# Embedding gathers that skip clamped indices, with the slot refilled by ScalarE

## What was changed

GpSimd's gathers get a bound: an index above the last row of the last table is skipped, and its place in the slot keeps what it held. From tile 2 on, VectorE adds 1,048,576 to each index that clamps to a table's last row, which puts it above the bound. The last rows of all tables are loaded once into every partition of a new buffer (128 x 3,328 elements), and ScalarE copies that buffer over a slot's rows behind the output copy of the slot's tile. GpSimd waits for that copy before it gathers into the slot again. The gathers of tiles 0 and 1 carry the bound too, with no index above it.

```diff
+    BEYOND = 1 << 20
+        beyond = sb("beyond", [P, TILES - SLOTS, TABLES])
+        last_rows = sb("last_rows", [P, TABLES, D])
...
+            sp.dma_start(last_rows[:, :, :],
+                         bass.AP(tensor=tables.tensor, offset=(VOCAB - 1) * D,
+                                 ap=[[0, P], [VOCAB * D, TABLES], [1, D]])).then_inc(last_loaded, 16)
...
+            last_row = pool.to_reg(TABLES * VOCAB - 1)
             with pool.Fori(0, STEPS) as i:
                 for s in range(SLOTS):
 
+                    pool.wait_ge(refilled[s], i + 1)
                     pool.wait_ge(idx_ready[s], i + 1)
                     pool.sem_inc(gather_begun, 1)
                     for n in range(TABLES):
                         pool.indirect_dma_start(
                             out=rows[s][:, n, :], out_offset=None, in_=table_rows,
                             in_offset=bass.IndirectOffsetOnAxis(ap=idx[s][:, n:n + 1], axis=0),
+                            bounds_check=last_row, oob_is_err=False,
                         ).then_inc(gathered[s][n // GROUP], 16)
...
+            for s in range(SLOTS):
+                act.sem_inc(refilled[s], 1)
...
+            act.wait_ge(last_loaded, 16)
...
                     act.wait_ge(out_sb_free, SLOTS * i + s + 1)
                     act.activation(out_sb[s][:, :], out_ps[:, :], ACT.Copy).then_inc(out_copied, 1)
 
+                    act.activation(rows[s][:, :, :], last_rows[:, :, :], ACT.Copy).then_inc(refilled[s], 1)
...
+            dve.tensor_scalar(beyond[:, :, :],
+                              out_ps[:, SLOTS * TABLES:TILES * TABLES].rearrange("p (t n) -> p t n", n=TABLES),
+                              float(VOCAB - 1), float(BEYOND), ALU.is_ge, ALU.mult).then_inc(idx_step, 1)
+            dve.wait_ge(idx_step, 8)
+            dve.tensor_tensor(row_idx[:, SLOTS:TILES, :], row_idx[:, SLOTS:TILES, :], beyond[:, :, :], ALU.add)\
+                .then_inc(idx_step, 1)
+            dve.wait_ge(idx_step, 9)
             dve.memset(pairT[:, :, :], 1.0).then_inc(ones_ready, 1)
```

More of the change, by code:

```diff
@@ L46, in recommender_kernel @@
     MLP_LOADS = 5 + K1
+    BEYOND = 1 << 20
+    assert BEYOND > TABLES * VOCAB and BEYOND + TABLES * VOCAB < 1 << 24
     table_rows = tables.rearrange("t v d -> (t v) d")
@@ L106, in recommender_kernel @@
         wp_loaded = sem("wp_loaded")
+        last_loaded = sem("last_loaded")
         ident_zeroed = sem("ident_zeroed")
@@ L121, in recommender_kernel @@
         gather_begun = sem("gather_begun")
+        refilled = slot_sems("refilled")
         gathered = [[sem(f"gathered{s}_{k}") for k in range(GROUPS)] for s in range(SLOTS)]
```

## The program it belongs to

```python
N_CAT, VOCAB, D = (26, 6250, 128)      # B = 2048, MLP = [512, 256, 128], PROJ = 512
h = jax.nn.relu(dense @ W0 + b0)
h = jax.nn.relu(h @ W1 + b1)
b_mlp_out = h @ W2 + b2
emb = jax.vmap(lambda tbl, idx: tbl[idx])(emb_tables, emb_indices)
sparse = jnp.transpose(emb, (1, 0, 2))
T = jnp.concatenate([b_mlp_out[:, None, :], sparse], axis=1)
Z = jnp.einsum('bnd,bmd->bnm', T, T)
row, col = jnp.triu_indices(N, k=1)
combined = jnp.concatenate([b_mlp_out, Z[:, row, col]], axis=1)
return combined @ Wp + bp
```

## Baseline

| | |
|---|---|
| time, median of 3 runs | 544.44 us (544.42 to 546.26) |
| span of the profiled execution | 542.9 us |
| GpSimd (POOL) busy | 394.0 us, 73% |
| TensorE (PE) busy | 339.6 us, 63% |
| ScalarE (ACT) busy | 124.2 us, 23% |
| VectorE (DVE) busy | 96.2 us, 18% |
| gathers' DMA queue | 27.29 MB, 34.1% of 16 engines |

### Its profile

One profiled execution on the slowest core, in us unless ns is written; L12 is line 12 of the kernel. 1 busy time (PEld: TensorE's weight loads), 2 busy tenths in 40 slices (PEclk: granted clock), 3 DMA queues, 4 the chain that ended last, 5 costly groups with the idle time before them and its releaser, 6 DMA issues.

```text
span 542.9 us, 11498 instructions
## 1 busy us (share of the span) xinstructions
PE 339.6 (63%) x4960; PEld 212.2 (39%) x4960; DVE 96.2 (18%) x117; ACT 124.2 (23%) x182; POOL 394.0 (73%) x423
## 2 busy tenths in 40 slices
PE   2395648972697628966388745667258761787426
PEld 2263333641455314543245524244144531445213
DVE  3021111111211211211112111202012120211111
ACT  3231201412132301322113221322112221131211
POOL 4777777777777777777777777777777777777750
PEclk9767765686767756776577665978556895667857
DMA  6333433333343333434334343333434334343330
GB/s 154 67 54 54 74 56 71 52 56 70 51 72 53 72 54 50 72 52 71 54 65 61 51 72 52 72 53 57 66 55 69 52 72 53 52 72 52 72 47 19
DMA packets 17915, 33.57 MB, mean 62 GB/s; under 512 B 7788, under 2 KB 8684, under 8 KB 17882
## 3 DMA queue, kind: packets, MB, share of 16 engines
q0 software_dynamic: 13312, 27.29, 34.1%
q1 hardware_dynamic: 3191, 5.39, 2.9%
q10 hardware_dynamic: 1404, 0.79, 0.6%
HBM read 29.25 MB, written 4.19 MB: 62 GB/s over the span
## 4 chain that ended last, share of the span: by engine, by line
POOL 71%; issue 24%; PE 2%; DMA 1%; DVE 1%; ACT 0%; POOLq 0%
POOL rows L192 71%; DMA rows<-in_L_rec_emb_tables_dram,idx 1%; DMA raw_idx<-in_r_emb_indices_dram 1%; PE gram_ps L264 1%; PE out_ps L276 1%; PE trans_ps L255 0%; DVE vecT L392 0%; DVE prod L403 0%; POOLq L55 0%; ACT pairs L344 0%; POOLq L186 0%; ACT vecT L334 0%; PE pair_ps L271 0%; ACT out_sb L348 0%; DVE pairT L405 0%
## 5 line engine op out<-in xcount | busy, mean ns | idle before, releaser
L192 POOL DMA_INDIRECT rows<-in_L_rec_emb_tables_dram,idx x416 | 393.1, 945 | 131.4 <-issue 126.5
L255 PE MATMUL trans_ps<-ident,rows 128*128 128x128 f32 x416 | 94.1, 367 | 127.0 <-DMA rows<-in_L_rec_emb_tables_dram,idx 111.2
L255 PEld LDWEIGHTS trans_ps<-ident,rows 128*128 128x128 f32 x416 | 62.2, 184 | 173.9 <-issue 93.5
L392 DVE COPY vecT<-trans_ps 128x512 f32<-128x512 f32 (+1 forms) x56 | 61.3, 1095 | 317.0 <-PE trans_ps L255 317.0
L334 ACT ACTIVATE vecT<-trans_ps 128x512 f32<-128x512 f32 (+1 forms) x56 | 61.9, 1105 | 145.2 <-PE trans_ps L255 145.0
L276 PE MATMUL out_ps<-wp_pair,pairT 117*128 117x512 f32 (+1 forms) x96 | 68.7, 874 | 10.4 <-DVE pairT L405 10.4
L264 PE MATMUL gram_ps<-vecT 128*27 128x27 f32 x4096 | 61.1, 220 | 19.6 <-ACT vecT L334 6.8
L264 PEld LDWEIGHTS gram_ps<-vecT 128*27 128x27 f32 x4096 | 55.3, 132 | 29.4 <-issue 18.0
L226 PE MATMUL mlp_ps<-features,w_sb 14*128 14x256 f32 x64 | 31.6, 586 | 15.1 <-DMA wp_pair<-in_L_rec_Wp_dram 8.3
L230 PE MATMUL mlp_ps<-h,w_sb 128*128 128x256 f32 x128 | 41.1, 479 | 0.0
L276 PEld LDWEIGHTS out_ps<-wp_pair,pairT 117*128 117x128 f32 (+1 forms) x96 | 23.5, 260 | 38.6 <-issue 24.9
(11 more groups left out here) (36 smaller groups left out, 80.5 us busy)
## 6 DMA issues: line engine op xcount, KB each, us to landing
rows<-in_L_rec_emb_tables_dram,idx POOLq DMA_INDIRECT x416, 3.4
out_dram<-out_sb SPq DMA_DIRECT2D x16, 256.0 KB, 2.4
w_sb<-in_L_rec_W_dram ACTq DMA_DIRECT2D x1, 512.0 KB
wp_pair<-in_L_rec_Wp_dram SPq DMA_DIRECT2D x14, 26.0 KB
wp_mlp<-in_L_rec_Wp_dram SPq DMA_DIRECT2D x1, 256.0 KB
raw_idx<-in_r_emb_indices_dram SPq DMA_DIRECT2D x1, 208.0 KB
w_sb<-in_L_rec_W_dram ACTq DMA_DIRECT2D x1, 128.0 KB
wp_pair<-in_L_rec_Wp_dram SPq DMA_DIRECT2D x6, 18.0 KB
```

Of the source, the lines that this page charges most:

```text
L192: pool.indirect_dma_start(out=rows[s][:, n, :], out_offset=None, in_=table_rows, in_offset=bass.IndirectOffsetOnAxis(ap=idx[s][:, n:n + 1] ...
L255: mm = pe.transpose(trans_ps[g % 2][:, n % GROUP, :], rows[s][:, n, :], ident[:, :])
L392: dve.tensor_copy(vecT[s][:, :, 1 + GROUP * k:1 + GROUP * k + m].rearrange("d b n -> d n b"), trans_ps[0][:, 0:m, :]).then_inc(copied_dve, 1)
```

## Timing with the edit

The edit cost 3.9% of the run time.

The changed kernel takes 565.63 us (median of 4 runs, 565.55 to 567.55) against 544.43 us before: a ratio of 1.0388, with a 95% interval of 1.0365 to 1.0411. It is slower by 21.2 us.

A forecast was written before the change was run, and what follows sets the result against it. The prediction took GpSimd's making of gathers, not bytes, to bound the kernel. It added 8 us of index comparisons to 544.4 us, with the refill off the path, for about 552 us, range 490 to 575.

The forecast's parts named there:

- GpSimd's gathers set the time: Whole kernel: 416 gathers of 945 ns with gaps of about 0.30 us make 518 of 542.9 us.
- A skipped index is looked at but still keeps an entry: GpSimd's gathers: an out-of-range index becomes an empty entry rather than being saved, so the gather keeps its shape.
- The comparisons cost 2% of a gather: GpSimd's gathers: a comparison for each of 128 indices adds about 19 ns, or 8 us over 416 gathers.
- The refill of 2.9 us has 12 us to spare: ScalarE's refill of 3,328 elements after tile 6's output copy: slot 0 is ready near 254.5 us, wanted at 266.42.
- TensorE takes up the delay of ScalarE's copies: Tile loop: the refill delays ScalarE's copies by about 2.9 us, absorbed by TensorE, which waits for gathers anyway.
- The last refill adds half a microsecond at the end: End of the kernel: the refill behind the last store may add half a microsecond.
- The strongest case for faster: GpSimd's gathers: skipped indices cost no entry, 945 to about 790 ns on 364 gathers, 488 us; faster given 0.34.

## Review

### Why the direction was right and the size was wrong

The main cause of the measured 21.2 us: the bound lengthens every one of the 416 gathers on GpSimd, which sets the pace from start to end, from 945 to 997 ns. 416 x 52 ns = 21.6 us. With the bound alone put on the kernel before, and nothing skipped or refilled, the time was 566.45 us against 544.90 and a gather took 996 ns. With all of the change but the bound it was 545.33 us, and a gather took 945 ns.

- *GpSimd's gathers set the time, and the change is worth what it does to one gather, times 416.* Right. The last gather starts 21.6 us later (546.66 against 525.03). The span grew by 20.8 us, as 0.8 us was won back behind that gather.
- *A skipped index is looked at but still keeps an entry, so skipping saves GpSimd nothing.* Right, though it was assumed without a row that showed it. A gather takes 997 ns on average in the changed kernel, 997 ns again in the kernel where all gathers from tile 2 on skip every row, and 996 ns with the bound alone and no row skipped. Within the changed kernel twenty of the 26 tables have some seven eighths of their rows skipped from tile 2 on, and six have hardly any; the gathers of both average 0.997 us. The entry shows in the packets' sizes: a packet of 8 rows has 4,096 bytes before and 32 bytes with all of them skipped, 4 for each row.
- *The comparisons cost 2% of a gather, about 19 ns, or 8 us in all.* This is the step that failed. That the bound makes a gather longer was right, and the term was mis-sized: the bound costs 52 ns, 5.5% of a gather, 2.7 times what was put down. The 2% rested on no row. The trace of before has one kind of gather alone, with 128 rows and no bound, so it could not size the term, and the forecast of 552 us carried that guess whole. In a kernel with four kinds of gather the bound cost 48 ns for 128 rows and 30 to 32 ns for 64, so by a straight line through the two sizes most of the cost goes with the number of indices, as the prediction thought. What GpSimd does in the 52 ns is not shown.
- *The refill of 2.9 us has 12 us to spare, and TensorE takes up the delay of ScalarE's copies.* Right in the steady stages: the refill took 2.97 us, and in the middle of the run slot 0 was ready 14.6 us before its next gather. TensorE's waits for ScalarE's copies ahead of its transposes grew from 4.9 to 31.6 us and those for gathers fell from 111.2 to 75.4, and no gather started later for it. The spare time is much smaller at the start, where the broadcast load holds ScalarE: the first refill ended at 70.9 us in the changed kernel and slot 0 was wanted at 74.54. In the kernel with all of the change but the bound, whose gathers are faster, GpSimd did wait for it, with a gap of 1.18 us instead of 0.30, once.
- *The last refill adds half a microsecond at the end.* Right: from the last output copy to the end it took 3.7 us instead of 3.2. What was not thought of is that gathers which move fewer bytes land sooner (a median of 2.4 us from issue instead of 3.4), and that this shortens the end by about 1.1 us.
- *The strongest case for faster: a skipped index costs no entry, and a gather falls to 790 ns.* It did not happen, and the 155 ns rested on no row. A gather of 64 rows without a bound takes 915 to 919 ns where one of 128 takes 957, so a row is worth about 0.6 ns, and two thirds of 128 rows (85) about 53 ns, by an estimate from these rows. By this estimate even a free skip would have won no more than the bound costs.

The Trainium skill, in "DMA: Bandwidth & Descriptors", section "Anatomy of one DMA — SWDGE (gpsimd) path", calls descriptor generation small and says that many descriptors can be emitted before the added cost shows. The trace agrees in the second point: 64 rows fewer saved only about 40 of 957 ns. The same section of the Trainium skill fits a DMA of this path by 2.0 us plus the bytes at 436 GB/s. The gathers that move almost nothing land after 2.1 us, which agrees. For full gathers of 65,536 bytes this fit of the Trainium skill would give an estimated 2.15 us, and the trace has 3.4, so there the measurement decides.

### What to carry to other kernels

Ask first whether the engine that sets the pace pays for bytes, for entries or for instructions: here a gather costs about 0.9 us of GpSimd plus 0.3 us of gap with 64 or with 128 rows, so leaving rows out of it saves nearly nothing, and the number of gathers is what counts: with 192 more of them, and the bound on about half, the kernel took 789.7 us instead of 544.90. A bound is not free on such a path: it cost 52 ns on each gather of 128 rows, whether or not anything was skipped. A cost for which the trace has no row is the one to measure by itself, or to give a wide range, before a forecast is hung on it.

### What the runs showed of the hardware

- The bound of an indirect gather of 128 rows of 512 bytes costs GpSimd 52 ns (945 to 997), the same with none, some seven eighths or all of the rows skipped. With 64 rows it is 30 to 32 ns.
- A gather with half the rows is only 38 to 42 ns shorter on GpSimd (957 to 915 to 919), and lands 0.7 us sooner (2.7 against 3.4 us).
- A skipped row of 512 bytes keeps an entry of 4 bytes. A gather has 32 packets with 128 rows, with 64, and with all 128 skipped. The median time from issue to landing falls from 3.4 us to 2.4 with two thirds of all rows skipped, and to 2.1 with every row of tiles 2 to 15 skipped.
- ScalarE's copy of 3,328 elements in each partition, SBUF to SBUF, takes 2.97 us, and GpSimd's gathers beside it kept their 945 ns.
